# Two heads in the 128 rows of an attention's output product

### What does this kernel compute?

```python
kv_c = kv @ W_kvc                                   # [b, k, 64]
q_c = q @ W_dq                                      # [b, q, 96]
q_nope = (q_c @ W_uq).reshape(b, lq, H, HD).transpose(0, 2, 1, 3)
q_rope = _rope((q_c @ W_qr).reshape(b, lq, H, R).transpose(0, 2, 1, 3), lq)
k_nope = (kv_c @ W_uk).reshape(b, lk, H, HD)
v = (kv_c @ W_uv).reshape(b, lk, H, HD)
k_rope = _rope(kv_c @ W_kr, lk)
scores = (einsum('bhqd,bkhd->bhqk', q_nope, k_nope) + einsum('bhqr,bkr->bhqk', q_rope, k_rope)) * scale
attn = softmax(where(good[:, None], scores, NEG))
out = einsum('bhqk,bkhd->bqhd', attn, v).reshape(b, lq, H * HD)
x = x + out @ W_o
```

### What was edited?

The values' product now puts two heads into the 128 rows of the output product, one in each half of 64 rows, and `c` is prepared for pairs of heads: half as many columns, 8 preparatory products in place of 12 (the second matmul of a pair accumulates into the bank of the first, through zero padded weights). The two halves (value high and value low) of a head's attention are summed ahead: ScalarE copies the lower 64 rows out of PSUM, VectorE adds the halves into `oT`, ScalarE rounds the sum to its high part, and POOL subtracts that to get the low part. The additions stand between VectorE's maxima of the next group, the high parts between ScalarE's exponentials, the low parts between POOL's normalisations. The output product has 12 matmuls a group in place of 24. The scores of units 2 and 3 wait for the sums, since they share the banks.

```diff
-    PRODUCTS = 12
+    PRODUCTS = 8
...
-                for j in range(2):
-                    h = 2 * n - 8 + j
-                    last = pe.matmul(self.bank(n)[:, j * D:(j + 1) * D], self.uvT2[:, h, :], self.wo[:, h, :],
-                                     start=True, stop=True)
+                for j in range(4):
+                    h = 4 * n - 16 + j
+                    last = pe.matmul(self.bank(n)[:, j // 2 * D:(j // 2 + 1) * D], self.uvT2[:, h, :], self.wo[:, h, :],
+                                     start=j % 2 == 0, stop=j % 2 == 1)
...
+            def output_low(n, p):
+                pool.wait_ge(s_oh, 2 * n + p + 1)
+                pool.tensor_tensor(oT_lo[:, p], oT[:, p], oT_hi[:, p].bitcast(F32), ALU.subtract).then_inc(s_ol, 1)
+
             for t in range(2):
                 rope_sum(0, t)
             for n in range(0, B * NG):
-                for u in range(3):
+                for u in range(2):
                     normalise(n, u)
+                    if n:
+                        output_low(n - 1, u)
+                normalise(n, 2)
                 rope_sum(n + 1, 0)
                 normalise(n, 3)
                 rope_sum(n + 1, 1)
+            for p in range(2):
+                output_low(B * NG - 1, p)
...
-            def outputs_high(n):
+            def low_parts(n):
                 for p in range(2):
                     act.wait_ge(s_o, 2 * n + p + 1)
-                    act.activation(oT_hi[:, 2 * p:2 * p + 2, :], oT_bank(p), ACT.Copy).then_inc(s_oh, 1)
+                    act.activation(o_low[KVC:, p], bank[6 + p][KVC:, :], ACT.Copy).then_inc(s_olow, 1)
+
+            def output_high(n, p):
+                act.wait_ge(s_oT, 4 * n + 2 * p + 2)
+                act.activation(oT_hi[:, p], oT[:, p], ACT.Copy).then_inc(s_oh, 1)
 
             def softmaxed(n):
-                exps(n, (0, 1, 2))
+                for p in range(2):
+                    exps(n, (p,))
+                    if n:
+                        output_high(n - 1, p)
+                exps(n, (2,))
                 q_copy(n + 1, 0)
                 exps(n, (3,))
                 q_copy(n + 1, 1)
...
+            def output_summed(n, p):
+                dve.wait_ge(s_olow, 2 * n + p + 1)
+                if p == 0:
+                    wait_from_one(dve, s_ol, 2 * n)
+                for j in range(2):
+                    cols = slice(j * S, (j + 1) * S)
+                    dve.tensor_tensor(oT[j * KVC:(j + 1) * KVC, p], bank[6 + p][0:KVC, cols], o_low[KVC:, p, cols],
+                                      ALU.add).then_inc(s_oT, 1)
+
...
                     for j in range(2):
                         masked_negmax(dve, prob[:, u, j, :], bank[4 + u][:, j * S:(j + 1) * S], bias[:, 2 * b + u // 2, :],
                                       nmax[:, u, j:j + 1]).then_inc(s_max, 1)
+                    if n and u < 2:
+                        output_summed(n - 1, u)
                     if u >= 2:
                         inverse(u - 2)
...
-                outputs_low(cur.n)
                 maxima(nxt.n, nxt.outer)
...
-                    if u == 2:
-                        wait_from_one(pe, s_ol, 2 * g.n)
+                    if u >= 2:
+                        wait_from_one(pe, s_oT, 4 * g.n + 2 * u - 6)
...
-                    for h in range(HG):
-                        head = bass.ds(g.inner * HG * D + h * D, D)
-                        last = split3(pe, Y[:, t * D:(t + 1) * D], (oT_hi[:, h, tokens(t)], oT_lo[:, h, tokens(t)]),
-                                      (c_hi[:].rearrange("p h d -> p (h d)")[:, head],
-                                       c_lo[:].rearrange("p h d -> p (h d)")[:, head]), h == 0, h == HG - 1)
+                    for p in range(2):
+                        pair = g.inner * 2 + p
+                        last = split3(pe, Y[:, t * D:(t + 1) * D], (oT_hi[:, p, tokens(t)], oT_lo[:, p, tokens(t)]),
+                                      (c_hi[:, pair, :], c_lo[:, pair, :]), p == 0, p == 1)
```

More of the change, by code:

```diff
@@ L735, in keep @@
         self.wa_hi, self.wa_lo = sb("wa_hi", [QC, H1, FW], F32R), sb("wa_lo", [QC, H1, FW], F32R)
-        self.c_hi, self.c_lo = sb("c_hi", [P, H1, D], F32R), sb("c_lo", [P, H1, D], F32R)
+        self.c_hi, self.c_lo = sb("c_hi", [P, H1 // 2, D], F32R), sb("c_lo", [P, H1 // 2, D], F32R)
     def begin(self, mem):
@@ L766, in product @@
                 self.wa_lo[:, heads, 0:KVC], LA_SCALE
-        heads = slice(2 * n - 8, 2 * n - 6)
+        pairs = slice(2 * n - 8, 2 * n - 6)
         view = lambda v: v.rearrange("p (h d) -> p h d", h=2)
-        return view(self.bank(n)[:]), view(self.exact[n % 2][:]), self.c_hi[:, heads, :], self.c_lo[:, heads, :], 1.0
+        return view(self.bank(n)[:]), view(self.exact[n % 2][:]), self.c_hi[:, pairs, :], self.c_lo[:, pairs, :], 1.0
     def tensor_latent(self, pe):
@@ L1326, in latent_attention @@
         s_o, s_oh, s_ol = sem("oT_in_psum"), sem("oT_hi_ready"), sem("oT_lo_ready")
+        s_olow, s_oT = sem("low_part_copied"), sem("parts_summed")
         s_y, s_add = sem("y_in_psum"), sem("residual_added")
@@ L1396, in latent_attention @@
         pT_hi, pT_lo = sb("pT_hi", [P, 2, HG, S], F32R), sb("pT_lo", [P, 2, HG, S], F32R)
-        oT_hi, oT_lo = sb("oT_hi", [P, HG, S], F32R), sb("oT_lo", [P, HG, S], F32R)
+        o_low = sb("o_low", [P, 2, 2 * S])
+        oT = sb("oT", [P, 2, S])
+        oT_hi, oT_lo = sb("oT_hi", [P, 2, S], F32R), sb("oT_lo", [P, 2, S], F32R)
         block = mem.enter_context(nc.Block())
@@ L1406, in latent_attention @@
         heads = lambda tile: tile[:].rearrange("p (h n) -> p h n", h=HG)
-        oT_bank = lambda p: bank[6 + p][:].rearrange("p (h n) -> p h n", h=2)
         def pT_view(t, u):
@@ L1478, in step @@
                 q_high(nxt.n)
-                outputs_high(cur.n)
+                low_parts(cur.n)
                 softmaxed(nxt.n)
@@ L1483, in finish @@
                 pT_high(last.n)
-                outputs_high(last.n)
+                low_parts(last.n)
+                for p in range(2):
+                    output_high(last.n, p)
             pipelined(act, B, NG, begin, step, finish)
@@ L1526, in pT_low @@
                                       ALU.subtract).then_inc(s_pTl, 1)
[L1528 to L1532, removed]
             def residual(n, b):
@@ L1555, in finish @@
                 pT_low(last.n)
-                outputs_low(last.n)
+                for p in range(2):
+                    output_summed(last.n, p)
                 residual(last.n, last.outer)
@@ L2191, in layout @@
     uvT = i["L1_xattn_W_uv"].reshape(KVC, H1, HD1).transpose(2, 1, 0)
-    d["uvT2"] = c(np.concatenate([uvT, uvT], axis=2))
+    uvT2 = np.zeros((HD1, H1, 2 * KVC), np.float32)
+    uvT2[:, 0::2, 0:KVC], uvT2[:, 1::2, KVC:] = uvT[:, 0::2], uvT[:, 1::2]
+    d["uvT2"] = uvT2
     d["la_wo"] = c(i["L1_xattn_W_o"].reshape(H1, HD1, D).transpose(1, 0, 2))
```

### Where does the old version spend its time?

The page is one execution under the profiler, slowest core; times in us unless marked ns, Lnnn a source line. Parts: engine busy times, 40 slices in busy tenths (PEclk is TensorE's granted clock), DMA queues, the critical chain, the costliest instruction groups (busy, mean ns, idle before and its releaser), DMA issues. The chain is left out here.

```text
span 1473.3 us, 22497 instructions
## 1 busy us (share of the span) xinstructions
PE 1297.1 (88%) x7968; PEld 1098.4 (75%) x7968; DVE 1016.3 (69%) x2712; ACT 773.2 (52%) x1990; POOL 472.9 (32%) x602
## 2 busy tenths in 40 slices
PE   3699947999879999927999999999999599999998
PEld 2566615888668888826888889888888388888887
DVE  7699978544568888757887888778777544444444
ACT  1477725333257777735567666666576333333332
POOL 2211145122124444425344444535443112211121
PEclk8799977999989999968999999999999799999999
DMA  7000010111000000021000001000000211111111
GB/s 276 1 1 1 1 49 5 33 44 44 11 1 1 1 1 1 1 106 37 1 23 15 30 1 37 29 1 1 1 1 1 73 33 44 44 54 44 44 43 40
DMA packets 13340, 43.32 MB, mean 29 GB/s; under 512 B 2118, under 2 KB 3846, under 8 KB 11465
## 3 DMA queue, kind: packets, MB, share of 16 engines
q1 hardware_dynamic: 13228, 41.88, 8.5%
HBM read 40.82 MB, written 1.05 MB: 28 GB/s over the span
## 5 line engine op out<-in xcount | busy, mean ns | idle before, releaser
L1007 POOL TENSOR_TENSOR f_w_lo<-f_stage,f_w_hi 128x768 fp32r<-128x768 f32 x49 | 90.6, 1850 | 349.6 <-ACT f_w_hi L1033 349.6
L1065 ACT ACTIVATE f_act_hi<-f_act_f 128x512 fp32r<-128x512 f32 x98 | 62.0, 633 | 230.9 <-DVE f_act_f L1173 230.9
L1778 POOL TENSOR_TENSOR ga_prob<-ga_prob,ga_rinv 128x128 f32<-128x128 f32 (+1 forms) x256 | 120.6, 508 | 182.4 <-DVE ga_rinv L1922 182.4
L1170 DVE TENSOR_TENSOR f_gate_up<-bank,f_silu_gate 128x512 f32<-128x512 f32 x98 | 67.8, 692 | 147.0 <-PE bank L79 147.0
L77 PE MATMUL bank<-f_h_hi,f_w_hi 128*128 128x512 f32 x392 | 156.2, 398 | 0.0
L78 PE MATMUL bank<-f_h_lo,f_w_hi 128*128 128x512 f32 x392 | 154.9, 395 | 0.0
L79 PE MATMUL bank<-f_h_hi,f_w_lo 128*128 128x512 f32 x392 | 153.6, 392 | 0.0
L77 PE MATMUL bank<-f_w_hi,f_act_hi 128*128 128x256 f32 x392 | 129.0, 329 | 2.6 <-DVE f_act_lo L1175 2.6
L1175 DVE TENSOR_TENSOR f_act_lo<-f_act_f,f_act_hi 128x512 fp32r<-128x512 f32 x98 | 67.9, 693 | 68.5 <-ACT f_act_hi L1065 68.5
L1843 ACT ACTIVATE ga_prob<-ga_prob,ga_nmax 128x128 f32<-128x128 f32 (+1 forms) x256 | 112.6, 447 | 0.0
L79 PE MATMUL bank<-f_w_hi,f_act_lo 128*128 128x256 f32 x392 | 110.9, 283 | 0.0
(11 more groups left out here) (352 smaller groups left out, 4165.7 us busy)
## 6 DMA issues: line engine op xcount, KB each, us to landing
f_stage<-in_f_weights SPq DMA_DIRECT2D x49, 384.0 KB, 3.0
ga_stage_w<-in_ga_w SPq DMA_DIRECT2D x4, 1280.0 KB, 5.6
ga_stage_wo<-in_ga_wo SPq DMA_DIRECT2D x4, 1024.0 KB, 4.8
la_wo<-in_la_wo SPq DMA_DIRECT2D x1, 2048.0 KB, 16.1
x<-in_x SPq DMA_DIRECT2D x1, 1024.0 KB, 5.3
la_ctxT<-in_ctxT SPq DMA_DIRECT2D x1, 1024.0 KB, 7.2
qa_mask<-in_mask SPq DMA_DIRECT2D x1, 1024.0 KB, 10.8
la_uvT<-in_uvT SPq DMA_DIRECT2D x1, 1024.0 KB, 11.7
```

Source lines behind the costliest of these rows:

```text
L1007: pool.tensor_tensor(w_lo[j][:], stage[j][:], w_hi[j][:].bitcast(F32), ALU.subtract).then_inc(s_lo, 1)
L1065: act.activation(act_hi[c][:], act_f[:], ACT.Copy).then_inc(s_ahi, 1)
L1170: dve.tensor_tensor(gu[:], UP[:], sg[:], ALU.mult).then_inc(s_gu, 1)
L1778: pool.tensor_tensor(prob[:, h, cols], prob[:, h, cols], rinv[:, h, t:t + 1].broadcast_to([P, cols.stop - cols.start]), ALU.mult).then_inc ...
```

### How fast was the old version?

| what | before |
|---|---|
| time, median of 3 runs (lowest, highest) | 1474.08 us (1473.63, 1475.45) |
| profiled execution: its time, its span | 1475.08 us, 1473.3 us |
| TensorE busy in the span | 1297.1 us (88%) |
| from 424 to 632 us: TensorE busy, of 208 us | 195.76 us |
| same stretch: VectorE, ScalarE, POOL busy | 163.27, 148.64, 85.90 us |
| same stretch: granted TensorE clock | 0.99 |
| same stretch: matmuls that turn probabilities (L1601), idle before them | 7.9 us, released by POOL |
| same stretch: normalisations on POOL (L1423), idle before them | 106.4 us, released by VectorE's row inverses |

### What was expected?

TensorE, busy 195.8 of 208 us, was taken as the limit, nearly tied with a second loop through softmax and POOL. 2.0 to 2.3 us for each of 15 periods, 30 to 35 us, less 2 to 4: 1503 us, range 1486 to 1516.

### What happened to the run time?

The kernel became slower by 3.9%, 59 us.

What follows compares the result with a forecast made beforehand.

Steps and rivals of the forecast that it cites:

- TensorE's saved matmuls give nothing: Output product, 12 of 24 matmuls fewer: frees 1.41 us of TensorE per group, worth no more than TensorE's short waits allow.
- the loop through the softmax: Second loop nearly tied with TensorE: scores, maxima, exponentials, row inverses, POOL's normalisations and rotary sums, turned tiles, next scores.
- The preparation gives 2 to 4 us: Preparation loses four products; of TensorE's 4.1 us wait for the last, 2 to 4 us counted as gain.
- The four additions make POOL start 0.9 us later: VectorE, ahead of first row inverse: four additions at 0.35 us, first maximum some 0.5 us earlier; POOL starts 0.9 later.
- The price of 0.35 us for an addition: VectorE's additions of 256 columns: 0.35 us each, estimated from the pace of the maxima and the low part.
- The low parts, and the output product behind them, cost 1.1 to 1.4 us: POOL: two low parts of 0.7 us between normalisations, 0.6 us gap regained; then 0.3 to 0.6 us behind the output product.
- The step that failed: Output product waits for second low part; residual, second rotation and turned low parts behind it add 0.3 to 0.6 us.
- The way to the other side: POOL's 6.66 us wait before each group hides the low parts; 16 x 1.41 us gained, near 1449 us; faster: chance 0.08.

### Why was the prediction right in direction and too small by half?

The main cause of the measured loss is the place of the low parts in POOL's order: behind its first and second normalisation, while the output product, next in TensorE's order, waits for them. With the two low parts moved ahead of the first normalisation, and nothing else changed, the kernel took 1488.25 instead of 1533.51 us: 45 of the 59 us. About 30 of them are the later chain itself and about 15 the clock: with TensorE's waits filled with matmuls whose results are dropped, and every wait kept, the kernel took 1518.22 us. About 13 us stay with the low parts moved; a period takes 13.69 us then, against 12.76 before. The sums between the maxima have a part in that: with them ahead of the maxima as well, the kernel took 1483.98 us.

- **TensorE's saved matmuls give nothing: right, as far as shown.** The prediction took TensorE, busy for 94% of the stage, to be nearly tied with the loop through the softmax. With all added work placed ahead of the softmax a period took 12.95 us at full clock against 12.76 before, though TensorE was busy for 1.5 us less of it. That kernel still had the additions, so the saved matmuls were not measured by themselves.
- **The preparation gives 2 to 4 us: right, though its size holds only to a few us.** The first group's first normalisation came 3.5 us earlier (424.32 against 427.84). Of the five experiments, with the same preparation, four had it at 422.5 to 424.6 us and one, with half of the additions, at 428.3.
- **The four additions make POOL start 0.9 us later: the right term, too small.** From the first scores of a group to POOL's first normalisation there were 3.73 us before (525.32 to 529.05) and 5.27 after (547.59 to 552.86): 1.54 us instead of 0.9, some 10 us more over 15 periods. The price of 0.35 us for an addition was the pace of maxima that overlap one another. The additions took 0.42 us each and 0.87 as a pair, and the next maximum began only behind them: from one unit's first maximum to the next it went from 0.69 to 1.70 us, 1.01 for each pair instead of 0.70. The Trainium skill, "VectorE: DVE Perf Modes", section "Two Vector instructions with no wait between them", gives a model: an instruction whose inputs or output start in another group of 32 partitions than the last one's is held until the ones ahead have finished. The additions read from partition 64 and write from 0 and 64 in turn, and the trace agrees with the model, with 0.87 us for two of 0.42. The same page's section "The TRN2 errata — SBUF-src ops pay a fixed extra latency per instruction" has a time for an fp32 addition that goes by elements per partition; an estimate from it is 0.42 us for 256. The trace agrees: an addition on 64 partitions took 0.418 us, and the rotation's product of 256 columns on 128 partitions 0.415, so half the rows saved nothing.
- **The low parts, and the output product behind them, cost 1.1 to 1.4 us: right, at full clock.** From POOL's first normalisation to the next group's first scores there were 9.03 us before (516.29 to 525.32); with all waits filled there were 10.43 (546.84 to 557.27), 1.40 more.
- **The step that failed: the output product behind the second low part was priced with its matmuls at 0.118 us, and the clock was put at nothing.** The prediction had TensorE wait for the second low part and added 0.3 to 0.6 us for what stands behind, but did not ask what the wait does to the clock. Behind idle times of 1.05, 0.73 and 2.01 us in a group the granted clock fell to 0.50, the matmuls stepped at 0.21 us, and a period took 16.95 us where it takes 15.69 with the waits filled: 1.26 us that no term of the sum held. The one period of the kernel after that stayed at 1.00, with the same 2.01 us of waiting, agrees: its matmuls stepped at 0.12 us and it took 15.68. The Trainium skill, "TensorE: Matmul & The Clock Gate", section "What's actually happening", says that the lower clock is the default and activity releases it. The trace agrees as far as it goes: 0.50 behind the waits in most periods, 1.00 in every period with the waits filled.
- **Left out of the sum: the last group.** From its first normalisation to the copy of `x` there were 19.25 instead of 13.32 us, 5.9 us more. 4.7 of them come ahead of its values' product (10.10 us behind the first normalisation instead of 5.40): the output product of the group before waits 3.39 us for the second low part and runs at the low clock (0.50), and the turned probabilities stand behind it. So this is in the main the same wait once more; with the low parts ahead of the first normalisation the last group took 14.09 us. The other 1.2 us come behind: its output has no softmax beside it, so lower half, sum, high part and low part follow one another.

Together: the 15 periods cost 42.5 us at full clock (233.08 us with the waits filled, 190.58 before), where the prediction had 30 to 35, and 13.7 us more for the clock (246.79). The last group costs 5.9, the preparation gives 3.5: 58.6 us.

The way to the other side, that POOL's wait ahead of each group would hide the low parts, named the right place: POOL was idle there for 8.27 us after the change. But the change did not put them there. With them there it was still no gain, 1488.25 us, and with the sums moved ahead of the maxima too it was 1483.98.

### What carries over to other kernels?

Work that fits into an engine's idle time has to stand in that idle time: here two operations of 0.7 us a group, behind the first and the second normalisation instead of ahead of the first, cost 45 us in all. When an engine that is 94% busy is nearly tied with a chain through others, relieving it may gain nothing, as here, and a new wait on it can cost twice, as the wait and as matmuls at half clock behind it. Price an operation by the same kind of operation on the same partitions in the same place, not by the pace of neighbours that overlap.

### What was not expected of the hardware?

In 14 of the 15 periods of the kernel after the granted clock was below 1.00 in the mean, down to 0.50 for a whole output product, though no wait of TensorE in the group shown was longer than 2.01 us and it was busy for about 12 to 14 of 17 us. The longest wait alone does not decide it: with only that one filled the clock fell one stage earlier (0.51 from 554.24 to 557.60), and in one period of the kernel after it stayed at 1.00 behind the same 2.01 us. Nor do the two waits for the sums: with the low parts moved ahead these were still there, 26.8 us in all, and the clock stayed at 1.00 from the third period on. With all three filled it stayed at 1.00 throughout. What tells these cases apart stays open.

In the run with all added work ahead of the softmax, periods at 1.00 and 0.88 alternate from the fourth on, 12.95 and 14.33 us in the two shown, with the same program in both.
